# Low part of projection weights by an accumulating DMA instead of a GpSimd subtraction

## What was changed

ScalarE writes the high part as before and then, from the same raw weights, a negated copy into `wl_`, whose type rounds it. GpSimd issues a DMA that reads the raw weights of the step from HBM once more and adds them onto `wl_`; TensorE waits for the semaphore of that DMA. The next raw load waits for ScalarE's negated copy. Step 0's low part is still made by VectorE. GpSimd's loops over the groups are written out, and the instructions in them are the same otherwise.

```diff
--- before.py
+++ after.py
@@ -227,6 +227,8 @@
             sem("dtp_done"), sem("dtz_done"), sem("act_dt"), sem("cum_mm"), sem("dts_done"), sem("cum_done"))
         wdh_done, wdl_done = sem("wdh_done"), sem("wdl_done")
         raw_in = [sem(f"raw_in{i}") for i in range(2)]
+        wl_in = [sem(f"wl_in{i}") for i in range(2)]
+        neg_done = sem("neg_done")
         wo_in = [sem(f"wo_in{i}") for i in range(RING)]
         bd_in = sem("bd_in")
         wbc_in = sem("wbc_in")
@@ -274,6 +276,7 @@
 
             for r in range(AHEAD):
                 eng.wait_ge(raw_in[r], 16 * (2 * CTILES // 2 + 1))
+                eng.wait_ge(wl_in[r], 16 * (2 * CTILES // 2))
                 eng.wait_ge(wo_in[r], 16 * (2 * CTILES // RING + 1))
             eng.wait_ge(wbc_in, 16 * (2 * GROUPS + 1))
 
@@ -323,7 +326,10 @@
                 d = g - half * GROUPS
                 for s in range(SLOTS):
                     n = g * SLOTS + s
-                    wait(sp, wl_done, n + 1)
+                    if is_at(g, 0) and s == 0:
+                        sp.wait_ge(wl_done, 1)
+                    else:
+                        sp.wait_ge(neg_done, n)
                     sp.dma_start(wraw[:, s % 2, :], w_raw[d * SLOTS + s + AHEAD]).then_inc(raw_in[s % 2], 16)
                     wait(sp, y2_done, n - 1)
                     wait(sp, wol_done, n - 1)
@@ -424,9 +430,9 @@
                     if half < 2:
 
                         b1 = (s + 1) % 2
-                        pool.wait_ge(wh_done, n + 2)
-                        nc.gpsimd.tensor_tensor(wl_[:, b1, :], wraw[:, b1, :], wh[:, b1, :].bitcast(F32),
-                                                ALU.subtract).then_inc(wl_done, 1)
+                        pool.wait_ge(neg_done, n + 1)
+                        nc.gpsimd.dma_start(out=wl_[:, b1, :], in_=w_raw[(g - half * GROUPS) * SLOTS + s + 1],
+                                            accum_op=ALU.add).then_inc(wl_in[b1], 16)
                     if s == 0 and is_at(g, 0):
                         continue
                     pool.wait_ge(gsq_done, n)
@@ -451,7 +457,13 @@
                             out=lg[:, q, :], out_offset=None, in_=lora,
                             in_offset=bass.IndirectOffsetOnAxis(ap=idx_at[:, q:q + 1], axis=0)).then_inc(lora_in, 16)
 
-            run_groups(pool, group)
+            group(0, 0)
+            for g in range(1, GROUPS - 1):
+                group(g, 0, quant=True)
+            group(GROUPS - 1, 0, finish=True)
+            for g in range(GROUPS, 2 * GROUPS):
+                group(g, 1)
+            group(2 * GROUPS, 2)
 
 
             pool.wait_ge(evac_done, 2 * GROUPS)
@@ -522,7 +534,11 @@
                         project(pG, wbh[:, HID:2 * HID], wbl[:, HID:2 * HID], half).then_inc(bc_proj, 1)
 
                     def x_projection():
-                        pe.wait_ge(wl_done, n + 1)
+                        if first and s == 0:
+                            pe.wait_ge(wl_done, 1)
+                        else:
+                            pe.wait_ge(wh_done, n + 1)
+                            pe.wait_ge(wl_in[b0], 16 * (g * PAIRS + (s + 1) // 2))
                         if s == 0:
                             pe.wait_ge(bc_conv, 2 * g + 1)
                         else:
@@ -885,6 +901,8 @@
                         act.wait_ge(raw_in[(s + 1) % 2], 16 * (g * PAIRS + (s + 1) // 2 + 1))
                         wait(act, g_proj, n)
                         high_part(wh[:, (s + 1) % 2, :], wraw[:, (s + 1) % 2, :]).then_inc(wh_done, 1)
+                        nc.scalar.activation(wl_[:, (s + 1) % 2, :], wraw[:, (s + 1) % 2, :], ACT.Copy, scale=-1.0
+                                             ).then_inc(neg_done, 1)
                     if own and s == SLOTS - 1:
                         act.wait_ge(wbc_in, 16 * (g + 2))
                         high_part(wbh[:, :], wbc[:, 0:2 * HID]).then_inc(wbh_done, 1)
```

## The program it belongs to

```python
x = x + attn(quantise(x))            # changed part lies in attn
x = x + ffn(lora_linear(x))

def attn(u):                         # u: (1, L, 512)
    proj = u @ in_proj_w.T           # gate 8192, x 8192, B 1024, C 1024, dt 128 columns
    gate, xBC, dt = split(proj)
    xBC = silu(causal_conv4(xBC) + conv_b)
    y = ssd(x, A, B, C, D, softplus(dt + dt_bias))   # decayed sums in chunks of 32 tokens
    g = y * silu(gate)
    g = g * rsqrt(mean_over_group(g * g) + eps) * norm_w
    return g @ out_w.T
```

## Where the time went without the edit

| | before |
|---|---|
| time, median of 3 runs | 2112.5 us (2112.48 to 2117.13) |
| span of the profiled execution | 2115.6 us |
| TensorE busy (PE) | 1768.7 us, 84% |
| VectorE busy (DVE) | 1642.1 us, 78% |
| ScalarE busy (ACT) | 1107.5 us, 52% |
| GpSimd busy (POOL) | 681.4 us, 32% |
| subtraction of `wl_` on GpSimd (L428) | 128 times, mean 2516 ns, 322.0 us |
| hardware DMA queue | 146.12 MB, 21.6% of 16 engines' span |
| GpSimd's DMA queue | 2.10 MB, 0.3% |
| chain that ended last | PE 47%, DVE 28%, issue 14%, POOL 5%, ACT 4% |

### One profiled run, no edit

How to read it: one execution, slowest core, us unless ns; L and a number is a source line. 1 busy time by engine, 2 the same in 40 slices (tenths; PEclk the granted TensorE clock), 3 DMA queues, 4 the chain that set the end, 5 groups by cost and what they waited for, 6 DMA issues and landing times.

```text
span 2115.6 us, 27393 instructions
## 1 busy us (share of the span) xinstructions
PE 1768.7 (84%) x9352; PEld 1400.0 (66%) x9352; DVE 1642.1 (78%) x1867; ACT 1107.5 (52%) x1476; POOL 681.4 (32%) x424
## 2 busy tenths in 40 slices
PE   0001899898989898987778999999999999988998
PEld 0001677676767676765656777777777777776887
DVE  7998778989898989898966767676776767647664
ACT  3341566666666666653535665656566655634110
POOL 0000344444344444442304443434434444410000
PEclk9999999999999999998979999999999999999999
DMA  2000222222222222221222332223222232222000
GB/s 89 0 0 35 85 86 76 75 76 74 79 71 80 70 80 70 80 90 45 70 75 81 110 101 82 83 80 99 84 70 87 70 108 80 90 61 85 15 10 15
DMA packets 59580, 148.79 MB, mean 70 GB/s; under 512 B 10464, under 2 KB 10720, under 8 KB 59152
## 3 DMA queue, kind: packets, MB, share of 16 engines
q1 hardware_dynamic: 58960, 146.12, 21.6%
q0 software_dynamic: 576, 2.10, 0.3%
HBM read 129.30 MB, written 2.10 MB: 62 GB/s over the span
## 4 chain that ended last, share of the span: by engine, by line
PE 47%; DVE 28%; issue 14%; POOL 5%; ACT 4%; DVEq 0%; DMA 0%; ACTq 0%; SPq 0%; POOLq 0%
DVE zsel L1042 7%; PE ps_O L476 4%; PE ps_O L477 4%; PE ps_O L478 4%; PE ps_X L476 4%; DVE xc L1152 4%; PE ps_X L478 4%; PE ps_X L477 4%; DVE dsel L1042 4%; PE ps_G L476 3%; PE ps_G L478 3%; PE ps_G L477 3%; PE ps_Y L560 3%; DVE wol L1177 3%; POOL wl_ L428 2%
## 5 line engine op out<-in xcount | busy, mean ns | idle before, releaser
L428 POOL TENSOR_TENSOR wl_<-wraw,wh 128x1024 fp32r<-128x1024 f32 x128 | 322.0, 2516 | 181.6 <-ACT wh L804 181.6
L440 POOL TENSOR_TENSOR gacc<-gacc,gsq 128x512 f32<-128x512 f32 x112 | 165.4, 1477 | 654.3 <-ACT gsq L918 654.3
L1152 DVE SCALAR_TENSOR_TENSOR xc<-ps_X,wo,xc 128x496 f32<-128x496 f32 (+2 forms) x384 | 275.2, 717 | 70.3 <-ACT xc L878 60.9
L915 ACT ACTIVATE gh<-gg 128x512 fp32r<-128x512 f32 x128 | 80.6, 630 | 338.6 <-DVE gg L1172 338.6
L476 PE MATMUL ps_O<-woh,gh 128*128 128x512 f32 x512 | 217.6, 425 | 45.3 <-DVE acc L1195 23.0
L476 PE MATMUL ps_X<-xh,wh 128*128 128x512 f32 x512 | 216.8, 423 | 30.0 <-POOL wl_ L428 20.4
L1177 DVE SCALAR_TENSOR_TENSOR wol<-wo,woh 128x512 fp32r<-128x512 f32 x128 | 222.5, 1738 | 0.9 <-ACT woh L848 0.9
L476 PE MATMUL ps_X<-xh,wbh 128*128 128x512 f32 x64 | 28.7, 448 | 224.6 <-DVE xl L1016 216.8
L476 PE MATMUL ps_G<-xh,wh 128*128 128x512 f32 x512 | 212.8, 416 | 1.1 <-DVE v L1188 0.9
L477 PE MATMUL ps_O<-wol,gh 128*128 128x512 f32 x512 | 208.8, 408 | 0.0
L478 PE MATMUL ps_O<-woh,gl 128*128 128x512 f32 x512 | 208.4, 407 | 0.0
(11 more groups left out here) (290 smaller groups left out, 4255.2 us busy)
## 6 DMA issues: line engine op xcount, KB each, us to landing
wraw<-in_w_raw SPq DMA_DIRECT2D x130, 512.0 KB, 3.4
wo<-in_w_out SPq DMA_DIRECT2D x130, 259.5 KB, 3.5
bd<-sco SPq DMA_DIRECT2D x256, 64.0 KB, 2.0
wbc<-in_w_bc SPq DMA_DIRECT2D x17, 517.0 KB, 5.0
acc<-in_x_cols SPq DMA_DIRECT2D x4, 1024.0 KB, 6.5
stage<-in_w SPq DMA_DIRECT2D x4, 896.0 KB, 5.0
stage<-in_w2t SPq DMA_DIRECT2D x4, 896.0 KB, 4.8
acc<-in_x_rows SPq DMA_DIRECT2D x2, 1024.0 KB, 8.6
```

The source lines that it names most:

```text
L428: nc.gpsimd.tensor_tensor(wl_[:, b1, :], wraw[:, b1, :], wh[:, b1, :].bitcast(F32), ALU.subtract).then_inc(wl_done, 1)
L440: nc.gpsimd.tensor_tensor(gacc[:, :], gacc[:, :], src, ALU.add).then_inc(gacc_done, 1)
L915: nc.scalar.activation(gh[:, b1, :], gg[:, b1, :], ACT.Copy).then_inc(gh_done, 1)
L1152: ins = nc.vector.scalar_tensor_tensor(out=d[:, :, k:], in0=src[:, :, :L - k], scalar=w[:, CK - 1 - k:CK - k], in1=d[:, :, k:], op0=ALU.mu ...
```

## Expected

TensorE was taken to set the pace in the second half of the tokens, VectorE nearly in the first. 2112.5 us plus 162 us (second half) and 67 us (first half) of added waits gave 2340 us, range 2200 to 2540.

## Measured

The kernel now needs 14.9% more time.

| | before | after |
|---|---|---|
| time, median of 4 runs | 2112.49 us | 2425.22 us |
| ratio to before | | 1.1485, 95% interval 1.1457 to 1.1513 |
| span of the profiled execution | 2115.6 us | 2424.0 us |
| TensorE's granted clock, mean over the span | 0.973 | 0.928 |

The account below looks back on a forecast made before the run.

Parts of the forecast that it names:

- The free time in the chain: Plain step, ScalarE's rounding to TensorE's use of the low part: 5.34 us free, GpSimd's 2.52 us subtraction mostly hidden.
- The transfer, 7 us: Accumulating 512 KB transfer issued by GpSimd before the x projection: estimated 7 us, making the chain 8.2 us with handovers.
- the sum: Whole kernel: waits added on plain steps, 162 us and 67 us, 229 us in all on top of 2112.5 us.
- The two halves: Token halves: second loses 56 x 2.9 = 162 us; first, its step already about 13 us, 1.2 us each, 67 us.
- The eighth step: Last step of each group: B and C projections before it hide the new chain, so no loss there.
- VectorE's relief: VectorE's low part of the output weights: 1738 ns to nearer 700 ns, saving nothing where the transfer is awaited.
- The strongest way to the other side: Transfer lands within about 4 us of the second pass, hidden; some 50 us won, 2060 us; chance of faster 0.07.

## Review

### Why the forecast of a slower kernel was right, and where its terms were off

**The main cause.** The change puts a 512 KB transfer that reads, adds and writes its destination into the chain between the rounding of the weights and the x projection that uses them, where a GpSimd subtraction of 2.4 to 2.5 us had fitted, so TensorE waits for the weights. With the transfer left out, the kernel took 2040.6 us; with a plain transfer of the same bytes from the same queue, 2155.6 us (one run); with the accumulating one, 2425.2 us; with the accumulating one cut to an eighth of its bytes, 2109.9 us (one run). So the transfer costs 385 us, 270 of them by accumulating all its bytes, and the rest of the change gives 71 us back; a plain transfer would have cost 43 us against the kernel before.

**The free time in the chain.** The prediction read 5.34 us of room between the end of the rounding and the start of the next x projection in a plain step, and held that the subtraction was mostly hidden in it and the new chain would not fit. That holds. A second pass on ScalarE added to the kernel before, with the subtraction kept, cost 13 us in the whole kernel (2124.3 us), far from 1.05 us on each of 112 steps, though some of its cost may be offset by VectorE, which met the subtraction less often. TensorE's idle time ahead of the x projection rose from 30.0 to 322.4 us with the whole change.

**The transfer, 7 us.** This was an estimate from gathers of the same size (5.1 us) plus something for the destination's reading and for the raw load that starts beside it. Both reasons were right, but the gathers were a poor stand-in, since a plain transfer of the same bytes landed after 3.6 us, and one number stood for three. The transfer takes 5.4 us alone (a plain one 3.6), 7.8 us beside a raw load, and 9.4 us beside the raw load and the B and C weights. Hence step lengths in pairs, 12.5 us and 16 to 19 us, where the sum had 11.2 + 2.9 = 14.1 us throughout; it had too much for the one kind of step and too little for the other, and that the two nearly cancel is luck. Moving the raw load behind the x projection brought the kernel from 2425.2 to 2300.9 us.

**The step that failed: the long waits lower the clock.** The sum counted waits and not what TensorE does after them. The x projection took 2.91 us at full clock and 5.25 us behind a wait of 5.6 us, at a granted clock of 0.50. Of the 128 x projections 51 took over 4 us, and together the 128 took 92 us more than before (487.2 against 395.5). The sum had no term for this. The waits themselves were sized too low as well: TensorE's idle time ahead of the x projection rose by 292 us, where the sum had 229. All else in TensorE's span shrank by 76 us, so that the forecast came out only 85 us short (2340 against 2425) is in part luck. The runs bear the two terms out: the plain transfer in place of the accumulating one took away 210 us of waits and 57 us of the projections' own time, and the later raw load 95 and 31 us. No run kept the long waits at full clock, so the clock's worth is read from the traces and not measured by a change of its own.

**The two halves.** The prediction gave 162 us to the second half of the tokens and 67 us to the first. They lost 205 and 105 us. By the mean plain step of the inner groups, the second half went from 10.9 to 14.6 us, 3.7 us more and not 2.9; the first went from 12.2 to 14.2 us, 2.0 us more and not 1.2, as its step before had been taken as 13 us. The eighth step, said to be hidden behind the B and C projections, did not grow (17.5 and 17.4 us in the second half). That VectorE's selections, a part of the quantisation, hid some of the loss in the first half fits these numbers, but no run took them out.

**VectorE's relief.** The prediction held that VectorE's low part of the output weights would come from 1738 ns to nearer 700 ns once GpSimd no longer subtracts, and that this would save nothing while the transfer is awaited. Its mean went to 743 ns in the changed kernel, and the kernel got slower all the same; without the transfer the relief and the lost waits for GpSimd gave 71 us (2111.4 to 2040.6 us). The Trainium skill, in "SBUF — State Buffer", section "Who interferes with whom", says that a VectorE instruction with two SBUF inputs contends with a GpSimd instruction that reads SBUF; the trace agrees, for this instruction reads two tiles, and in the kernel before the 17 of them that met no subtraction took 741 to 767 ns and the others up to 2914, for a mean of 1738.

**The strongest way to the other side.** It was a transfer that lands within about 4 us of the second pass and stays hidden, with 50 us won. The plain transfer does land after 3.6 us when alone, and even so, with the raw loads moved away too, the kernel took 2108.8 us, 0.9983 of before. So this run gave back the 71 us that the kernel without a transfer had won. It did not keep the transfer hidden in every step, though, and no run did, so whether 2060 us could be had that way stays open. Most of what shows of the reason in the second half lies in the step where the group's B and C weights load: there a plain transfer still landed after up to 7.2 us, and the step took 14.4 us in the second half against 11.0 us without a transfer.

### What to carry to other kernels

Before a DMA takes over work from an engine, set its time from issue to landing against the room that the replaced instruction had in its chain, and not against that instruction's duration; here 2.5 us on GpSimd became 5.2 to 10.3 us. Look which semaphore releases the new transfer and which others it releases at the same moment: two loads let go by the same instruction land together and late. And add to a long wait of TensorE what the lower clock takes from the products behind it, here up to 2.3 us a projection.

### What the runs showed of the hardware

- An accumulating transfer of 512 KB from HBM onto SBUF kept the 16 DMA engines busy for 3.1 us, a plain one 1.6 us; alone they landed after 5.4 and 3.6 us. At 64 KB, accumulating, the median to landing was 2.9 us.
- Its issue on GpSimd took 888 ns, and the plain one's 592 ns; cut to an eighth of the bytes, the accumulating one's still took 886 ns.
- A raw load of the same size starting beside it added 2.4 us to the accumulating transfer and 0.9 us to the plain one.
- Of the changed kernel's x projections, the 50 behind waits of TensorE of 3.1 us or more ran in part or wholly at a granted clock of 0.50 and took over 4 us, up to 5.5 us; the 76 behind waits of 1.6 us or less took 3.1 us.
